# Pairwise field products of a recommender: other places for the fours' transposition in TensorE's order, and for the dense rows' stores in SP's

**Profiler page.** How to read it: one execution, slowest core, us unless ns; L and a number is a source line. 1 busy time by engine, 2 the same in 40 slices (tenths; PEclk the granted TensorE clock), 3 DMA queues, 4 the chain that set the end, 5 groups by cost and what they waited for, 6 DMA issues and landing times.

```text
span 843.3 us, 20752 instructions
## 1 busy us (share of the span) xinstructions
PE 740.7 (88%) x7600; PEld 491.1 (58%) x7600; DVE 654.5 (78%) x605; ACT 502.0 (60%) x3281; POOL 492.8 (58%) x518
## 2 busy tenths in 40 slices
PE   0378999899988999999969999899699999979998
PEld 0345665566645665566545666566456655556885
DVE  3667997889868997799767988898689978977321
ACT  4446674758446856667455847585566747665542
POOL 7777777777777777774777547775777350000000
PEclk9969999999989999999989999999999999999999
DMA  7722123212222222222131222222222121160100
GB/s 230 224 65 52 31 69 84 53 38 55 65 54 52 66 53 65 52 66 43 41 72 34 58 52 54 53 66 47 66 53 65 39 61 27 26 238 14 51 0 1
DMA packets 50333, 53.42 MB, mean 63 GB/s; under 512 B 16436, under 2 KB 37428, under 8 KB 50232
## 3 DMA queue, kind: packets, MB, share of 16 engines
q1 hardware_dynamic: 33848, 35.29, 15.2%
q0 software_dynamic: 16384, 16.81, 9.3%
HBM read 31.07 MB, written 4.33 MB: 42 GB/s over the span
## 4 chain that ended last, share of the span: by engine, by line
PE 64%; DVE 13%; issue 11%; POOL 4%; SPq 4%; DMA 3%; ACT 1%; DVEq 0%; ACTq 0%
PE t_ps L505 27%; PE z_ps L519 20%; DVE product L734 11%; PE t_ps L495 4%; PE x_ps L475 3%; SPq L376 2%; DVE x_lo L700 2%; POOL nat L452 2%; POOL landing L452 2%; PE t_ps L554 2%; PE t_ps L556 2%; PE t_ps L555 2%; PE z_ps L529 1%; DMA z_scratch<-z_stage 1%; DMA xe<-xt 1%
## 5 line engine op out<-in xcount | busy, mean ns | idle before, releaser
L734 DVE TENSOR_TENSOR product<-t_ps,xt 128x1024 f32<-128x1024 f32 x368 | 434.8, 1218 | 91.6 <-PE t_ps L505 87.7
L452 POOL DMA_INDIRECT landing<-tbl,ids_sb x384 | 366.8, 955 | 157.0 <-issue 114.9
L616 ACT ACTIVATE product<-product 128x64 f32<-128x64 f32 x1536 | 368.2, 244 | 24.3 <-DVE product L734 23.0
L505 PE MATMUL t_ps<-x_hi,k_hi 64*128 64x256 f32 x1600 | 257.7, 316 | 63.8 <-DVE x_lo L700 36.2
L616 ACT ACTIVATION_READ_ACCUMULATOR product<-product 128x1 f32 x1536 | 291.9, 190 | 0.0
L505 PEld LDWEIGHTS t_ps<-x_hi,k_hi 64*128 64x128 f32 x1600 | 156.9, 190 | 185.4 <-DVE product L734 124.4
L505 PE MATMUL t_ps<-x_hi,k_lo 64*128 64x256 f32 x1600 | 231.1, 282 | 0.0
L505 PE MATMUL t_ps<-x_lo,k_hi 64*128 64x256 f32 x1600 | 230.7, 282 | 0.0
L519 PE MATMUL z_ps<-product,selector 128*32 128x512 f32 x1600 | 210.5, 644 | 0.3 <-DVE product L734 0.3
L599 ACT ACTIVATE xt<-x_ps 128x512 f32<-128x512 f32 x64 | 38.4, 599 | 238.6 <-PE x_ps L475 238.6
L505 PEld LDWEIGHTS t_ps<-x_hi,k_lo 64*128 64x128 f32 x1600 | 157.8, 191 | 1.5
(11 more groups left out here) (45 smaller groups left out, 410.7 us busy)
## 6 DMA issues: line engine op xcount, KB each, us to landing
xe<-xt SPq DMA_DIRECT2D x128, 64.0 KB
xe<-xt SPq DMA_DIRECT2D x64, 128.0 KB
k_raw<-kern SPq DMA_DIRECT2D x15, 512.0 KB, 4.4
landing<-tbl,ids_sb POOLq DMA_INDIRECT x384
z_scratch<-z_stage SPq DMA_DIRECT2D x16, 256.0 KB
z_raw<-z_scratch SPq DMA_DIRECT2D x4, 1024.0 KB, 10.4
nat<-tbl,ids_sb POOLq DMA_INDIRECT x128, 2.4
z_scratch<-dense_t SPq DMA_DIRECT2D x64, 2.0 KB
```

The lines of the kernel that those rows point to most:

```text
L452: pool.indirect_dma_start(out=to[:, t, a, :], out_offset=None, in_=tables[f][:, :], in_offset=bass.IndirectOffsetOnAxis(ap=ids_sb[:, c * T ...
L505: last = pe.matmul(t_ps[:, g % T_SLOTS, group, half, :], k[n // K_STEPS][rows, n % K_STEPS, :], x[rows, (c * FOURS + two // 2) % X_SLOTS, ...
L616: last = act.activation(place, place, ACT.Copy, accum_out=z_nat[:, t, block % 2, row:row + 1])
L734: dve.tensor_tensor(out, t, x, op=ALU.mult).then_inc(products_done, 1)
```

**Old kernel.**

| | before |
|---|---|
| time, median of 3 | 841.78 us (836.3 to 842.73) |
| the profiled execution: time, span | 845.08 us, 843.3 us |
| granted TensorE clock, mean | 0.962 |
| TensorE busy | 740.7 us (88%) |
| VectorE busy | 654.5 us (78%) |
| ScalarE busy | 502.0 us (60%) |
| GpSimd busy | 492.8 us (58%) |
| idle of VectorE before a product, until a contraction of L505 | 88.2 us, 86 times |
| idle of TensorE before a contraction, until x_lo of L700 | 36.2 us, 25 times |
| idle of VectorE before a product, until xe is copied | 13.9 us, 3 times |

**Computes.**

```python
e = jnp.stack([tbl_0[ids[:, 0]], ..., tbl_31[ids[:, 31]]], axis=1)     # 2048 x 32 x 64
row, col = np.triu_indices(32, k=1)                                    # 496 pairs
z = jnp.einsum('bni,oni,bno->bn', e[:, row], kernel, e[:, col])        # 2048 x 496
h = jnp.concatenate([z, dense_ctx], axis=1)                            # 2048 x 512
h = jnp.maximum(h @ W_top1 + b_top1, 0.0)
h = jnp.maximum(h @ W_top2 + b_top2, 0.0)
y = h @ W_top3
```

**Change tried.** Two tables get other places; in TensorE's loop the fours of an item come ahead of its sums and no more behind them; SP stores the dense rows of two chunks not right behind their last block of z but, for the first three pairs of chunks, behind the copies for the third xe of the next chunk, and for the last pair at the end. ScalarE and VectorE follow the same tables.

```diff
-FOUR_AT = (-11, -7, -4, 2, 10, 18, 26, 34)
-FIRST_FOUR_AT = (-1, -1, 2, 5, 13, 18, 28, 40)
+FOUR_AT = (-10, -7, -4, 0, 6, 12, 22, 32)
+FIRST_FOUR_AT = (-1, -1, 2, 5, 13, 16, 27, 38)
...
                 sp.dma_start(z_dram[w, 2 * b:2 * b + 2, :, part * CHUNK:(part + 1) * CHUNK].rearrange("s p n -> p s n"),
                              z_stage[:]).then_inc(z_stored, 16)
-                sp.wait_ge(z_stored, (n + 1) * 16)
-                if part:
-                    for n, (rows, row) in enumerate(DENSE_ROWS):
-                        if rows // 2 == b:
-                            sp.dma_start(z_dram[w, rows, row:row + 1, :], dense_t[n:n + 1, w * WIDE:(w + 1) * WIDE])\
-                              .then_inc(dense_stored, 16)
+
+            def store_dense(w):
+                sp.wait_ge(z_stored, 2 * (w + 1) * BLOCKS * 16)
+                for n, (rows, row) in enumerate(DENSE_ROWS):
+                    sp.dma_start(z_dram[w, rows, row:row + 1, :], dense_t[n:n + 1, w * WIDE:(w + 1) * WIDE])\
+                      .then_inc(dense_stored, 16)
...
             for c in range(CHUNKS):
                 for p in range(1, FOURS // 2):
                     fill_xe(c, p)
+                    if p == 2 and c and c % 2 == 0:
+                        store_dense(c // 2 - 1)
...
+            store_dense(WIDES - 1)
             load_z(WIDES - 1)
...
             for g in range(TOTAL):
                 contract(g)
+                for c, q in fours_at(g):
+                    transpose_four(c, q)
                 for u in units_at(g):
                     sum_unit(u)
-                for c, q in fours_at(g):
-                    transpose_four(c, q)
```

**Estimate beforehand.** TensorE and VectorE hand three t_ps slots round, neither idle for long, so time is saved only where VectorE's stalls shorten. 841.8 - 10 - 9 + 1.5 gives about 824 us, range 814 to 836.

**Effect.** Faster: a run takes 4.9% less time than it did.

The kernel now takes 799.03 us (median of 4 runs, 797.14 to 800.4), against 841.54 us before (median of 4): a ratio of 0.9505, 95% interval 0.946 to 0.9549. The profiled executions have spans of 797.4 and 843.3 us, 45.9 us apart.

What follows compares the result with a forecast made beforehand.

Steps and rivals of the forecast that it cites:

- both terms of the sum: Savings from shorter VectorE stalls: 10 us over seven chunks around x_lo, and 9 us before chunks 2, 4 and 6 for xe.
- The x_lo term: Fours 3 and 4, contractions 6 and 14: x_lo waits go, about 1.5 us less in each of seven chunks, 10 us.
- the second wait: TensorE's wait for x_lo at contraction 14, claimed to go with the fours at 0 and 6.
- a visit that holds sums and a four: Shared visits, as at item 58: 0.43 us beside a split of 0.68, about 1.1 us of VectorE idle, seven a chunk.
- Visits without a four: The other visits of a chunk, priced at about 0.45 us of idle VectorE each.
- seven equal chunks: The saving of about 1.5 us a chunk was taken in each of seven chunks, 10 us.
- The xe term: Before chunks 2, 4 and 6, dense rows ahead of xe copies in SP's queue: VectorE's 3.42 us waits; three give 9 us.
- Chunk 0: First chunk: gathers hold some fours, and fours 5 to 7 come one or two items sooner: 1 to 2 us lost.
- The strongest way to the other side: Longer visits at 0, 2, 6 drain slots: two more 3.2 us stalls a chunk, 29 us more, about 853; slower: 0.05.

**Why the prediction was wrong.**

The time was forecast at 824 us, within 814 to 836, and came out at 799.03. The direction was right, and so was that the waits for x_lo and for xe go; both terms of the sum were too small.

**The main cause** of the 42 us is that TensorE no longer waits for x_lo in chunks 1 to 7, because the transpositions and the splits behind them come sooner. With the splits alone put back to where they were, behind the same products as before, and everything else of the change kept, the kernel took 832.13 us, 33 us more than the changed one. In the kernel before, TensorE stood idle for 1.74 us at contractions 6 and 22 of a chunk and then had to make four items' sums, while VectorE used up its three slots of t_ps and stood still. VectorE's stalls at items 7 and 23 were 3.2 us, or 1.55 us in some chunks; they are about 1.03 us now.

**The x_lo term was forecast at 1.5 us for a chunk, 10 us in all; it is the step that failed.** With the dense rows' stores already moved, the fours' new places and order took the kernel from 821.35 to 799.03 us, 22.3 us. The forecast took VectorE's idle time in a chunk from 12.3 to an estimated 10.3 us; it fell to 7.65, and the chunk from 88.7 to 83.6 us. The estimate does not add up either: seven visits with a four at 1.1 us, five others at 0.45 and one at 1.2 are 11.2 us and not 10.3, and 12.3 less 10.3 is 2.0 us and not 1.5. It also put the second wait at contraction 14, where TensorE waited 0.36 us; the long one was at contraction 22, for the four transposed at item 18, and went because that four is now at 12.

Its price of a visit that holds sums and a four, 1.1 us, came near at five of the seven (1.03 us behind items 6, 12, 22, 32 and 52). Two other assumptions did not hold:

- Visits without a four were priced at 0.45 us each. Those at items 17, 27 and 37 cost nothing now: ahead of items 18, 28 and 38 VectorE does not stand idle. Before, the stalls of 0.70 us at 18 and 19 and of 0.80 at 28 followed a wait for x_lo or a four beside the visit. The visits at 0 and 2 were put at 1.1 and 1.2 us and left stalls of 0.43 and 0.76; the one at 58, at 1.1, left 0.43. Read together, a visit has no price of its own: it costs what TensorE's lead in t_ps slots doesn't cover, and the lead is larger where TensorE hasn't just waited or transposed.
- The change was taken as worth the same in seven equal chunks. Before, they were not equal: 88.8, 91.8, 88.7, 96.3, 85.5, 91.7 and 92.9 us, on average 90.8, and now 84.0.

**Part of what a wait for x_lo cost was the clock behind it.** In chunk 3 of the kernel before the granted clock was 1.00 during the wait ahead of contraction 6 and 0.57 in the visit behind the wait, so that TensorE ran at 1.2 GHz for much of it and not at 2.4, and sixteen sums took 3.17 us. With matmuls of no use put into that wait, which itself stayed, the clock was 1.00 in the visit, the sums took 1.92 us, and in the profile all of the stalls at items 7 and 23 were 1.54 us; the kernel took 832.28 us, 6.6 us less than before at more work. The forecast read the 3.17 us visit as if it were part of the work and did not ask what had made it 3.17. The Trainium skill has this in "TensorE: Matmul & The Clock Gate", "What's actually happening": a monitor of the engine's activity sets its clock, at one of two levels. The trace agrees, with 0.57 behind the wait and 1.00 where the wait was filled.

**The xe term was forecast at 9 us (three chunks, 3 us each).** In the kernel before, sixteen stores of dense rows held SP's queue for 10.8 to 11.0 us ahead of xe's copies, in each of chunks 2, 4 and 6. With these stores moved alone the kernel took 821.35 us, 17.5 us less; with the new places of the fours but the stores as before it took 821.9 us, 22.9 us above the changed kernel. The size was misread in three ways. The 9 us came from one chunk of 91.80 us against a neighbour of 88.70, but the first had one fall of the clock less (1.54 us and not 3.14 at item 23), which hid 1.6 us of a loss of 4.7 us. The wait in that chunk was the shortest of the three: 3.42, 5.18 and 5.28 us, 13.9 in all, and each left another 1.0 to 2.4 us at item 18. And SP's wait for z's store, which went out with the dense rows, had also held the load of the dense layers' weights in the last chunk: it was issued 3.7 us behind that store before, and at once (0.4 us) with the stores moved alone. ScalarE waited 7.5 us for the weights before and 4.3 after.

**Sharing the visits is a loss, not a gain.** The forecast had it only inside its count of idle time, as the 1.1 us of a shared visit. With the fours one to four items later and between the visits (items 1, 8, 14, 26 and 34) the kernel took 788.39 us, 10.6 us less than the changed one. The kernel with the sums ahead of the fours, which shares the visits and was timed beside it, took 795.95 us, 7.6 us more. A four in a visit makes one long stretch without a contraction, more than the slots cover (1.03 us of stall at items 7, 13, 23 and 33); apart, it is mostly hidden (0.53, 0, 0.44 and 0.44 us there). Some of that comes back elsewhere, 1.0 us more at item 3 and 0.79 at 28, and still a chunk has 1.35 us less of idle time (82.4 us for 83.6). Less cleanly, since the places of the fours differ in more than that, the same step shows with x_lo late: 832.13 us in the visits and 821.35 mostly outside.

So the whole change can be told as -17.5 us (dense rows), -33 us (x_lo in time), +10.6 us (into the visits), together -40 of the 42 measured. These are steps along one chain of four kernels, from 838.86 over 821.35 and 788.39 to 799.03 us, so that they add up by construction; what is left is the difference between two medians of the kernel before, 841.54 and 838.86 us.

**The order in a visit, fours ahead of the sums,** moved nothing that these runs can show: 795.95 us with the sums first, ratio 0.9489, and 0.9505 for the changed kernel, within their intervals.

**Chunk 0** was forecast 1 to 2 us slower and was 2.1 us slower in the profile. That it was the new places is not shown: with those same places and the dense rows as before it took 97.6 us, as in the kernel before, and with the old places and the dense rows moved 101.1 us.

**The strongest way to the other side** was that the crowded visits at items 0, 2 and 6 would drain the slots and TensorE would idle. The stalls behind them are 0.43, 0.76 and 1.03 us. Stalls of 3.2 us, which this rival had for the changed kernel, come with a fall of the clock behind a wait, and the kernel before was the one that had them; in the profile of the kernel after, no visit behind contractions 6 and 22 took more than 1.93 us.

**What to carry to other kernels.**

Where two engines hand a few slots round, look for the first wait in time and not for the largest stall: here 1.74 us of TensorE's waiting, off to the side, became 3.2 us of VectorE's. Give small preparatory work (a transposition, a split) its place by when its result is needed, and let it stand apart from other work that produces nothing for the partner: here one stretch of both emptied the slots, and two short ones mostly did not. And before a saving is multiplied by the number of stages, compare all stages with each other; where they differ in a pattern, find the cause of the pattern first.

**What the runs showed of the hardware.**

The granted clock fell behind waits of TensorE of 1.73 to 1.99 us that came twice in a chunk, but not behind each of them. In the kernel with x_lo late, it fell behind all seven waits of 1.97 to 1.99 us at contraction 22 and behind none of the seven of 1.74 or 1.75 us at contraction 6; in the kernel before, it fell behind nine of fourteen waits of 1.73 to 1.75 us. In chunk 5 of the kernel before the wait is the same and the visit behind it takes 1.93 us:

```profile
506.63 0.38 PE L505 MATMUL t_ps<-x_hi,k_hi 64*128 64x256 f32 x2 [1.75 <-DVE x_lo L700]
...
507.54 1.93 PE L519 MATMUL z_ps<-product,selector 128*32 128x512 f32 x16
```

and its window shows the full clock (507.6 to 509.4 us):

```profile
507.60:509.40 1.80, 1.80 (x19) 0.36 (x18) 1.24 (x2) 1.80 (x17) 1.44 (x2) 1.00 0.65 139
```

The whole chunk then takes 85.5 us where others without a wait for xe take 88.7 and 88.8. What decides it from chunk to chunk was not tried. Whether it makes the spread of the runs is not shown, but the two go together: 833.99 to 846.19 us in 16 runs before, and 788.15 to 789.62 us in four runs with the fours ahead and outside the visits, where TensorE waits for x_lo only once a chunk and for 0.6 us. The Trainium skill, in "TensorE: Matmul & The Clock Gate", "What's actually happening", says of a kernel's start that the number of slow matmuls differs between runs of the same kernel. No run here shows that of the start; what differs here is later on and from chunk to chunk, with nine slowed visits of fourteen in the profile of before.
